# Gated feed-forward layer: the down product turned round, with tokens moving, as three fp32r products

**Profiler page.** One profiled execution on the slowest core, in us unless ns is written; L12 is line 12 of the kernel. 1 busy time (PEld: TensorE's weight loads), 2 busy tenths in 40 slices (PEclk: granted clock), 3 DMA queues, 4 the chain that ended last, 5 costly groups with the idle time before them and its releaser, 6 DMA issues. The chain is left out here.

```text
span 2990.9 us, 36426 instructions
## 1 busy us (share of the span) xinstructions
PE 2301.8 (77%) x12128; PEld 1519.5 (51%) x12128; DVE 1411.3 (47%) x3210; ACT 741.5 (25%) x944; POOL 619.5 (21%) x575
## 2 busy tenths in 40 slices
PE   1568888888799623999994578888889822899997
PEld 0234544445578522888884123322333322688886
DVE  6555556654454433223222677777777323232321
ACT  0012222224221110222220014444445501122221
POOL 2000000000122036244431200000000025344442
PEclk9889999999899855999997769999999955899999
DMA  4444444430100241233323534443341061233321
GB/s 127 79 59 60 60 65 65 65 58 9 57 14 21 102 70 23 54 70 98 62 51 84 95 43 57 63 64 54 55 64 23 6 159 24 50 81 67 94 56 21
DMA packets 164790, 181.83 MB, mean 61 GB/s; under 512 B 35710, under 2 KB 155678, under 8 KB 160160
## 3 DMA queue, kind: packets, MB, share of 16 engines
q1 hardware_dynamic: 134432, 150.14, 25.3%
q0 software_dynamic: 30208, 29.73, 6.6%
HBM read 122.58 MB, written 61.21 MB: 61 GB/s over the span
## 5 line engine op out<-in xcount | busy, mean ns | idle before, releaser
L553 DVE TENSOR_REDUCE b_row_max<-banks 128x1 f32<-128x512 f32 x512 | 331.5, 687 | 95.1 <-PE banks L665 84.6
L474 ACT ACTIVATE b_probs<-banks 128x1024 f32<-128x1024 f32 x256 | 255.3, 1024 | 308.4 <-PE banks L699 305.8
L665 PE MATMUL banks<-b_k_stack,b_q_stack 96*128 96x512 bf16 x512 | 196.8, 414 | 54.5 <-DVE b_row_max L553 49.2
L550 DVE TENSOR_REDUCE a_row_max<-banks 128x2 f32<-128x512 f32 (+1 forms) x256 | 155.7, 622 | 173.3 <-PE banks L660 164.7
L1164 PE MATMUL banks<-n_fc,n_hidT 128*128 128x256 f32 x1024 | 225.3, 381 | 1.5 <-ACT n_hidT L1064 0.9
L1164 PE MATMUL banks<-m_fc,m_hidT 128*128 128x256 f32 x1024 | 225.3, 381 | 1.5 <-ACT m_hidT L1064 0.9
L474 ACT ACTIVATE a_probs<-banks 128x1024 f32<-128x1024 f32 x128 | 129.8, 1024 | 357.6 <-PE banks L693 357.4
L1164 PEld LDWEIGHTS banks<-n_fc,n_hidT 128*128 128x128 f32 x1024 | 193.2, 190 | 31.1 <-ACT n_hidT L1064 5.5
L1164 PEld LDWEIGHTS banks<-m_fc,m_hidT 128*128 128x128 f32 x1024 | 193.2, 190 | 31.1 <-ACT m_hidT L1064 5.5
L1152 PE MATMUL banks<-n_rowsT,n_fc_parts 128*128 128x512 f32 x768 | 182.9, 398 | 2.0 <-DVE n_rowsT L1075 2.0
L1152 PE MATMUL banks<-m_rowsT,m_fc_parts 128*128 128x512 f32 x768 | 182.2, 397 | 2.0 <-DVE m_rowsT L1075 2.0
(11 more groups left out here) (225 smaller groups left out, 3505.2 us busy)
## 6 DMA issues: line engine op xcount, KB each, us to landing
m_fc<-in_fc SPq DMA_DIRECT2D x16, 1024.0 KB, 7.3
n_fc<-in_fc SPq DMA_DIRECT2D x16, 1024.0 KB, 7.1
qk_parts<-a_parts SPq DMA_DIRECT2D x32, 384.0 KB, 2.5
a_q_stack<-qk_parts SPq DMA_DIRECT2D x96, 128.0 KB, 7.0
a_k_stack<-qk_parts SPq DMA_DIRECT2D x96, 128.0 KB, 10.9
qk_parts<-b_parts SPq DMA_DIRECT2D x32, 384.0 KB, 2.5
b_q_stack<-qk_parts SPq DMA_DIRECT2D x96, 128.0 KB, 4.9
b_k_stack<-qk_parts SPq DMA_DIRECT2D x96, 128.0 KB, 8.2
```

Source lines behind the costliest of these rows:

```text
L474: act.activation(probs[:, r % 2, s, :], psum[:, 2 + 2 * (n % 2):4 + 2 * (n % 2), :].rearrange("p a c -> p (a c)"), ACT.Exp, scale=SCALE).t ...
L550: ins = dve.tensor_reduce(row_max[:, i, h:h + 2], scores, AX.X, ALU.max)
L553: ins = dve.tensor_reduce(row_max[:, i, h:h + 1], psum[:, k % 2, :], AX.X, ALU.max)
L665: ins = pe.matmul(bank, q_stack[0:SROWS, s, n % UPT, i * P:(i + 1) * P], k_stack[0:SROWS, s, n % UPT, :], start=True, stop=True)
```

**Starting point.**

| quantity | value |
|---|---|
| median of 3 runs | 2992.24 us (2991.74 to 2992.46) |
| profiled execution | 2992.98 us, span 2990.9 us |
| mean granted clock of TensorE | 0.89 of full speed |
| TensorE busy (matmul) | 2301.8 us, 77% |
| VectorE busy | 1411.3 us, 47% |
| ScalarE busy | 741.5 us, 25% |
| GpSimd busy | 619.5 us, 21% |
| first up product of the layer | starts at 785.86 us of the span |
| last statistics of the layer | start at 1022.62 us |

**Reference program.**

```python
def ffn(x, w1, w2, w3):
    return jax.nn.silu(x @ w1) * (x @ w3) @ w2
h = x + attention(layernorm(x, ln1_g, ln1_b), wq, wk, wv, wo)
out = h + ffn(layernorm(h, ln2_g, ln2_b), w1, w2, w3)
...
x = x + _L0_attn_a_ref(_layernorm(x, axis=-1), ...)
```

**Change tried.** The down product takes `w2` (split into a high and a low fp32r part before the loop) as the stationary tile and the 512 tokens of a hidden block as the moving one, in three fp32r products. Its result has features on the partitions, in one bank for each half of the features. It runs through the hidden blocks in order and waits for each block by itself, and not for the last one. Each hidden block is split by a copy on ScalarE and a subtraction on VectorE (`high`, `lower`). ScalarE copies the result to SBUF (`outT`), and TensorE turns it back into rows (`turn_back`) after the second block of the next sequence's up products, into the banks that the z transposes use. There VectorE adds it to the rows and takes the statistics (`add_out`). The first pair of sequences is now written out as well, since the first sequence has no earlier one to finish; the last one is finished behind the loop.

```diff
@@ -764,15 +764,19 @@
         zT = sb("zT", [P, 2, KD, SEQ], F32R)
         th = sb("th", [P, 2, SEQ])
         act_gate = sb("act_gate", [P, 2, SEQ])
-        hidT = sb("hidT", [P, KH, SEQ])
+        w2_parts = sb("w2_parts", [P, 2, KH, D], F32R)
+        hidT = sb("hidT", [P, 2, SEQ])
+        hid_parts = sb("hid_parts", [P, 2, KH, SEQ], F32R)
+        outT = sb("outT", [P, KD, SEQ])
         x_rows = sb("x_rows", [P, 2, TPS, D])
         gain_in, up_in, down_in = pr.sem("gain_in"), pr.sem("up_weights_in"), pr.sem("down_weights_in")
...
@@ -782,9 +786,13 @@
 
         def all_sequences(eng, pair):
 
-            with eng.Fori(0, NSEQ // 2 - 1) as it:
+            pair(0, True)
+            with eng.Fori(1, NSEQ // 2 - 1) as it:
                 pair(it, True)
             pair(NSEQ // 2 - 1, False)
+
+        def earlier(it, c):
+            return c > 0 or type(it) is not int or it > 0
 
         with nc.Block() as block:
 
@@ -822,6 +830,10 @@
                         act.wait_ge(z_turned, b * KD + k + 1)
                         act.activation(zT[:, 0, k, :], psum[:, k, :], ACT.Copy).then_inc(zT_high, 1)
 
+                def high(b, m):
+                    act.wait_ge(hid_done, b * KH + m + 1)
+                    act.activation(hid_parts[:, 0, m, :], hidT[:, m % 2, :], ACT.Copy).then_inc(hid_high, 1)
+
                 def pair(it, more):
                     for c in range(2):
                         b = it * 2 + c
@@ -832,12 +844,20 @@
                                 act.wait_ge(gate_ready, b * KH + m - 1)
                             act.activation(th[:, m % 2, :], psum[:, 2 + 2 * (m % 2), :], ACT.Tanh,
                                            scale=0.5).then_inc(tanh_ready, 1)
+                            if m:
+                                high(b, m - 1)
+                        high(b, KH - 1)
                         if more or c == 0:
                             turned(b + 1)
+                        for h in range(KD):
+                            act.wait_ge(down_done, b * KD + h + 1)
+                            act.activation(outT[:, h, :], psum[:, 6 + h, :], ACT.Copy).then_inc(outT_ready, 1)
 
                 act.wait_ge(up_in, 32)
-                for n, (wt, parts) in enumerate(((w1, w1_parts), (w3, w3_parts))):
-                    for k in range(KD):
+                for n, (wt, parts) in enumerate(((w1, w1_parts), (w3, w3_parts), (w2, w2_parts))):
+                    if n == 2:
+                        act.wait_ge(down_in, 16)
+                    for k in range(wt.shape[1]):
                         ins = act.activation(parts[:, 0, k, :], wt[:, k, :], ACT.Copy)
                     ins.then_inc(weights_high, 1)
                 turned(0)
@@ -860,6 +880,24 @@
                         dve.tensor_tensor(zT[:, 1, k, :], psum[:, k, :], zT[:, 0, k, :].bitcast(F32),
                                           ALU.subtract).then_inc(zT_ready, 1)
 
+                def lower(b, m):
+                    dve.wait_ge(hid_high, b * KH + m + 1)
+                    dve.tensor_tensor(hid_parts[:, 1, m, :], hidT[:, m % 2, :], hid_parts[:, 0, m, :].bitcast(F32),
+                                      ALU.subtract).then_inc(hid_ready, 1)
+
+                def add_out(b):
+                    dve.wait_ge(added, b * 2 + 2)
+                    for o in range(2):
+                        rows = h_res[:, bass.ds(b * TPS + 2 * o, 2), :]
+                        dve.wait_ge(out_turned, b * 2 + o + 1)
+                        dve.tensor_tensor(rows, psum[:, o, :].rearrange("p (i c) -> p i c", i=2), rows,
+                                          ALU.add).then_inc(down_read, 1)
+
+                        dve.wait_ge(down_read, b * 2 + o + 1)
+                        for i in range(2):
+                            ins = row_statistics(dve, stats["stat"], h_res, b * TPS + 2 * o + i)
+                    ins.then_inc(counted, 1)
+
                 def pair(it, more):
                     for c in range(2):
                         b = it * 2 + c
@@ -871,42 +909,38 @@
 
                             dve.wait_ge(tanh_ready, b * KH + m + 1)
                             if m >= 2:
-                                dve.wait_ge(hid_ready, b * KH + m - 1)
+                                dve.wait_ge(hid_done, b * KH + m - 1)
                             dve.scalar_tensor_tensor(out=act_gate[:, m % 2, :], in0=th[:, m % 2, :], scalar=1.0,
                                                      in1=psum[:, 2 + 2 * (m % 2), :], op0=ALU.add,
                                                      op1=ALU.mult).then_inc(gate_ready, 1)
                             dve.wait_ge(gate_ready, b * KH + m + 1)
-                            dve.scalar_tensor_tensor(out=hidT[:, m, :], in0=act_gate[:, m % 2, :], scalar=0.5,
+                            if m >= 2:
+                                dve.wait_ge(hid_ready, b * KH + m - 1)
+                            dve.scalar_tensor_tensor(out=hidT[:, m % 2, :], in0=act_gate[:, m % 2, :], scalar=0.5,
                                                      in1=psum[:, 3 + 2 * (m % 2), :], op0=ALU.mult,
-                                                     op1=ALU.mult).then_inc(hid_ready, 1)
+                                                     op1=ALU.mult).then_inc(hid_done, 1)
+                            if m:
+                                lower(b, m - 1)
+                            if m == 1 and earlier(it, c):
+                                add_out(b - 1)
+                        lower(b, KH - 1)
                         if more or c == 0:
                             turned(b + 1)
                         dve.wait_ge(x_in[c], it * 16 + 16)
                         for o in range(2):
                             rows = h_res[:, bass.ds(b * TPS + 2 * o, 2), :]
                             dve.tensor_tensor(rows, rows, x_rows[:, c, 2 * o:2 * o + 2, :], ALU.add).then_inc(added, 1)
-                        for o in range(2):
-                            rows = h_res[:, bass.ds(b * TPS + 2 * o, 2), :]
-
-                            dve.wait_ge(added, b * 2 + 2)
-                            dve.wait_ge(down_done, b * 2 + o + 1)
-                            dve.tensor_tensor(rows, psum[:, 6 + o, :].rearrange("p (i c) -> p i c", i=2), rows,
-                                              ALU.add).then_inc(down_read, 1)
-
-                            dve.wait_ge(down_read, b * 2 + o + 1)
-                            for i in range(2):
-                                ins = row_statistics(dve, stats["stat"], h_res, b * TPS + 2 * o + i)
-                        ins.then_inc(counted, 1)
 
                 normalise(0)
-                for n, (wt, parts) in enumerate(((w1, w1_parts), (w3, w3_parts))):
+                for n, (wt, parts) in enumerate(((w1, w1_parts), (w3, w3_parts), (w2, w2_parts))):
                     dve.wait_ge(weights_high, n + 1)
-                    for k in range(KD):
+                    for k in range(wt.shape[1]):
                         ins = dve.tensor_tensor(parts[:, 1, k, :], wt[:, k, :], parts[:, 0, k, :].bitcast(F32),
                                                 ALU.subtract)
                     ins.then_inc(weights_ready, 1)
                 turned(0)
                 all_sequences(dve, pair)
+                add_out(NSEQ - 1)
                 dve.wait_ge(counted, NSEQ)
 
             @block.tensor
@@ -919,13 +953,22 @@
                                                cst["ident"][:])
                         ins.then_inc(z_turned, 1)
 
+                def turn_back(b):
+                    pe.wait_ge(outT_ready, b * KD + KD)
+                    for i in range(TPS):
+                        for h in range(KD):
+                            at = (i % 2) * D + h * P
+                            ins = pe.transpose(psum[:, i // 2, at:at + P], outT[:, h, i * P:(i + 1) * P], cst["ident"][:])
+                        if i % 2:
+                            ins.then_inc(out_turned, 1)
+
                 def pair(it, more):
                     for c in range(2):
                         b = it * 2 + c
                         pe.wait_ge(zT_ready, b * KD + KD)
                         for m in range(KH):
                             if m >= 2:
-                                pe.wait_ge(hid_ready, b * KH + m - 1)
+                                pe.wait_ge(hid_done, b * KH + m - 1)
                             for n, parts in enumerate((w1_parts, w3_parts)):
                                 for k in range(KD):
                                     for w_part, z_part in SPLIT_PRODUCTS:
@@ -934,22 +977,30 @@
                                                         start=(k == 0 and w_part == z_part),
                                                         stop=(k == KD - 1 and w_part == 1))
                             ins.then_inc(up_done, 1)
+                            if m == 1 and earlier(it, c):
+                                turn_back(b - 1)
```

(33 more changed lines are left out.)

**Outcome.** Faster: a run takes 0.57% less time than it did.

| quantity | before | after |
|---|---|---|
| median | 2992.35 us (6 runs, 2989.98 to 2995.54) | 2974.96 us (6 runs, 2968.42 to 2980.71) |
| ratio | | 0.9943, 95% interval 0.9927 to 0.9958 |
| profiled span | 2990.9 us | 2978.3 us |
| the layer, from its own first mean to the next layer's | 254.96 us | 240.04 us |
| the rest of the profiled span | 2735.9 us | 2738.3 us |

A forecast was written before the change was run, and what follows sets the result against it. TensorE was taken to bound the layer. Six sequences (-5.7 us), the first (-3.3), the last (+1) and the `w2` split (+1) summed to -7 us, near 2985 us; predicted 2985.0 us, range 2979.5 to 2991.5.

The forecast's parts named there:

- the wait ahead of the down product goes: TensorE before the down product: its 1.26 us wait for the last hidden block vanishes, the first block being long ready.
- the down product, 36 fp32r matmuls for 24 in fp32: TensorE's down product: 36 matmuls of 512 columns take 8.3 us instead of 10.28 us, 2.0 us less a sequence.
- eight transposes back: TensorE, turning the down product's result into rows: adds 1.03 us a sequence.
- TensorE waits for hidden block 2: TensorE before up-product block 4: wants its banks at 12.1 us, VectorE finishes hidden block 2 later, some 1.3 us waiting.
- whole sequence: One sequence on TensorE: 29.13 us falls to about 28.2 us, 0.95 us less in each of six.
- The cheaper product: TensorE's down product in fp32r: 0.23 us a matmul, so 8.3 us instead of 10.28 us.
- the time at which hidden block 2 would be ready: VectorE's hidden block 2: done about 13.3 us after the sequence's up product begins.
- The forecast's own terms: VectorE to hidden block 2: gate at 6.5 us, two 0.69 us operations, subtraction 0.7, addition and statistics 3.2, block 1.4 us.
- The last sequence: Layer's end: a longer tail of copy, transposes and both additions about eats its own gain, counted as 1 us lost.
- The first sequence: Layer's start: has neither transposes back nor the new wait, so gains about 3.3 us.
- The split of `w2`: VectorE ahead of the loop: costs about 2 us, half hidden in a wait, so 1 us lost.

**Why the prediction was wrong.**

The direction was forecast, faster, but 7 us were forecast and 17.4 us were measured, below the low end of the range. In the layer itself the gain was 14.9 us (254.96 to 240.04 us); the remaining 2.5 us lie within what the unchanged layers vary by between executions (2731 to 2738 us), and no part of the change accounts for them.

**The main cause** of the measured gain is that the down product no longer waits for the last hidden block. With that edit alone in the kernel before, its down product still in fp32 and with rows out, the layer took 240.8 us and the kernel 2978.1 us: 14.15 of the change's 14.92 us. Some 1.1 of the 14.15 us are chance, as they lie ahead of the first up product and in the first up products, which this edit leaves alone; 13.0 us remain. The rest of the change nets out to 1 or 2 us. Turning the product round in fp32, with the copy, the transposes back and the moved addition, cost 11.6 us (layer 252.4 us with one fp32 product); the three fp32r products gave back 12.4 us. In the turned-round form the early start is also a condition: with the wait for the last block put back, the layer took 270.5 us and the kernel 3006.5 us, slower than before: TensorE then sat 2.9 to 3.0 us behind the transposes of each sequence, where it had sat 1.5 us, since the last block's split now lies on that way too, and the clock fell to half after some of the waits.

Step by step, per sequence of the middle six, forecast against trace:

| step | forecast | measured |
|---|---|---|
| the wait ahead of the down product goes | -1.26 us | -1.50 us |
| the down product, 36 fp32r matmuls for 24 in fp32 | -2.0 us | -2.02 us |
| eight transposes back | +1.03 us | +0.79 us |
| TensorE waits for hidden block 2 | +1.3 us | +0.66 or +0.89 us, 0.81 on average |
| whole sequence | 29.13 to 28.2 us | 29.13 to 27.19 us |

- **The cheaper product was right.** The kernel before issues 4 x 6 = 24 fp32 matmuls in a down product (the profile lists each as two, and the forecast spoke of 48). One of 256 columns took 10.28 / 24 = 0.43 us, one fp32r matmul of 512 columns 8.26 / 36 = 0.23 us. The Trainium skill (FP8 and Floating Point Precision, TensorE Precision Notes) says that true fp32 needs four passes through the array; the trace agrees roughly, with 1.67 ns a column against 0.45 ns, a factor of 3.7.
- **The step that failed most was the time at which hidden block 2 would be ready**, and with it the wait that the moved addition would cost. It was put at 13.3 us after a sequence's up product begins, and block 4 of the up product started after 861.22 - 848.57 = 12.65 us (12.57 us on average): 0.7 us a sequence. The wait is real, and it sits where it was forecast: with the addition split over two places the layer fell by another 4.2 us, 3.8 of them in the seven sequences where the split acts. Its size was wrong, in four small parts. The forecast's own terms add up to 13.18 us, not 13.3 us. The gate of block 1 began after 6.28 us, not 6.5 us (why is not shown). Its two operations and the subtraction took 1.93 us, not 2.08 us, because independent VectorE operations listed at 0.69 us follow one another every 0.61 us. The addition and its statistics took 2.99 us, not 3.2 us, because the two statistics, listed at 0.75 us, held VectorE for 0.67 us.
- **The transposes were priced by the length of their row, 1.03 us.** What they cost TensorE is the distance to the next start, 0.79 us. For the transposes back this made no difference to the sequence: they lie ahead of block 4, whose start VectorE sets, so with 0.79 us in their place TensorE would only have waited 0.24 us longer. For the forward transposes it did: the wait behind them, counted as 1.26 us, really held TensorE for 2.29 - 0.79 = 1.50 us before, and all of it went. That is the other 0.24 us a sequence.
- Together these are about 1 us in each of six sequences, and 11.6 us were gained there instead of 5.7 us.
- **The last sequence was forecast to lose 1 us and gained 0.4 us** (984.69 to 1016.44 us, 31.75 us, against 1024.49 - 992.31 = 32.18 us). Its tail, from the start of the down product, did grow, from 13.33 to 13.77 us: copy, transposes and both additions stand alone there. But with no transposes ahead of it, its down product had waited 2.13 us for the hidden block, and all of that went.
- The first sequence gained 3.8 us (3.3 forecast): 1.50 us of waiting, 2.02 us of down product, and 0.28 us because its up products happened to run shorter (18.84 against 19.12 us, both begun at half the clock).
- The split of `w2` delayed the first up product by 0.9 us (1 forecast): from the layer's first mean 785.86 - 769.53 = 16.33 us before and 793.63 - 776.40 = 17.23 us after. That the numbers meet is partly luck: the kernels without this split took 15.60 to 16.33 us there and those with it 17.06 to 17.23 us, so it costs 0.7 to 1.6 us.
- The parts add up to the layer's gain: 11.6 + 3.8 + 0.4 - 0.9 = 14.9 us, where the forecast had 5.7 + 3.3 - 1 - 1 = 7 us.

**What to carry to other kernels.**

Before a product is rebuilt, look at which operand its wait covers: where the accumulation runs block by block, waiting for each block in the first output tile cost a few lines here and brought some 13 of 14.9 us. Whether the three fp32r products would gain more with rows out and this early start, without the transposes back, no run shows. Price a group of pipelined matmuls by the distance to the next start and not by the length of its row, and a chain of operations by the distances between their starts; the differences look small (0.79 against 1.03 us, 0.61 against 0.69 us) but they add up over a loop. Then ask which engine sets the next start: work that lies inside another engine's wait, as the transposes back did here, costs nothing. When work is moved into a queue that feeds TensorE, move it in pieces: the same addition in two pieces was worth another 4 us or so.

**What the runs showed of the hardware.**

The same short wait can cost TensorE its clock or leave it. With the wait for the last hidden block put back, idle times of 2.64 to 2.74 us were followed by a granted clock of 0.50 (1.2 GHz) in three of seven sequences, which made the next 36 matmuls 1.4 us longer (9.65 against 8.29 us). In the other four, two of which had waited the same 2.64 us, it was 1.00 behind the wait. Eight transposes stood directly ahead of each of these waits, so that 3.67 to 3.77 us passed between the up product and the down product. In the last sequence, which has no transposes there, an idle time of 3.61 us was followed by 0.50 as well. The waits of 0.71 us in the changed kernel and of 1.26 us in the kernel before left the clock at 1.00. The Trainium skill (TensorE: Matmul & The Clock Gate, Part 1) describes a gate with two states, 1.2 and 2.4 GHz, whose moment of change varies from run to run; the windows of 0.50 and 1.00 here agree.
